# A routed expert layer: the first product of a routed tile in whole float32, with its expert's weights copied per tile by DMA

**Profile.** The page is one execution under the profiler, slowest core; times in us unless marked ns, Lnnn a source line. Parts: engine busy times, 40 slices in busy tenths (PEclk is TensorE's granted clock), DMA queues, the critical chain, the costliest instruction groups (busy, mean ns, idle before and its releaser), DMA issues.

```text
span 587.6 us, 11993 instructions
## 1 busy us (share of the span) xinstructions
PE 514.1 (87%) x3517; PEld 449.3 (76%) x3517; DVE 376.2 (64%) x1487; ACT 341.4 (58%) x1032; POOL 254.4 (43%) x275
## 2 busy tenths in 40 slices
PE   6566997997999899798998798998898989989990
PEld 6566786876778688777888786888787969879990
DVE  5876859676664875856775657586648584445462
ACT  4242575764655777355775365874457768778620
POOL 2064540177577500277300577000677017757164
PEclk9588999998999999999999799999899999999995
DMA  8932222433321220312220412121212135384142
GB/s 234 316 96 72 66 75 69 118 80 106 112 64 55 74 63 24 103 50 69 64 68 2 117 54 69 46 69 47 80 55 86 33 98 155 86 235 131 52 123 71
DMA packets 76572, 52.68 MB, mean 90 GB/s; under 512 B 5984, under 2 KB 72416, under 8 KB 76512
## 3 DMA queue, kind: packets, MB, share of 16 engines
q1 hardware_dynamic: 68320, 35.14, 20.9%
q0 software_dynamic: 8192, 16.79, 9.3%
HBM read 26.35 MB, written 25.56 MB: 88 GB/s over the span
## 4 chain that ended last, share of the span: by engine, by line
PE 56%; DVE 19%; issue 8%; POOL 7%; DMA 5%; ACT 4%; POOLq 0%; SPq 0%; DVEq 0%; ACTq 0%
PE ps L983 12%; PE ps L833 8%; PE ps L834 7%; PE ps L835 7%; POOL gath L654 5%; PE ps L1004 5%; PE ps L1051 4%; PE ps L1039 3%; POOL slots L641 3%; PE ps L999 2%; PE ps L907 2%; DVE stats L1111 2%; DVE x L1298 2%; DVE xg L1218 2%; PE ps L868 2%
## 5 line engine op out<-in xcount | busy, mean ns | idle before, releaser
L654 POOL DMA_INDIRECT gath<-slot_out,slot x128 | 123.7, 967 | 223.1 <-issue 170.9
L641 POOL DMA_INDIRECT slots<-xg,slot x128 | 127.3, 995 | 103.6 <-DVE slot L1272 65.5
L758 ACT ACTIVATE silu<-ps 128x256 f32<-128x256 f32 x248 | 95.6, 385 | 95.1 <-PE ps L835 94.1
L983 PEld LDWEIGHTS ps<-weights_out,hidT 128*128 128x128 f32 x736 | 107.8, 191 | 18.2 <-issue 5.7
L983 PE MATMUL ps<-weights_out,hidT 128*128 x736 | 113.7, 277 | 0.9 <-issue 0.4
L1312 DVE TENSOR_TENSOR hid<-silu,ps 128x256 f32<-128x256 f32 x184 | 76.7, 417 | 41.0 <-ACT silu L758 39.2
L833 PE MATMUL ps<-weights,rowsT_hi 128*128 x184 | 89.3, 485 | 9.6 <-DVE rowsT_lo L1085 9.2
L1085 DVE TENSOR_TENSOR rowsT_lo<-ps,rowsT_hi 128x128 fp32r<-128x128 f32 x184 | 52.9, 287 | 58.8 <-ACT rowsT_hi L780 58.0
L778 ACT COPY hidT<-ps 128x256 f32<-128x256 f32 x184 | 68.6, 373 | 24.1 <-PE ps L1004 18.3
L1004 PE MATMUL ps<-ident,hid 128*128 128x128 f32 x368 | 71.3, 276 | 5.7 <-DVE hid L1312 5.5
L834 PE MATMUL ps<-weights,rowsT_lo 128*128 x184 | 72.9, 396 | 0.0
(11 more groups left out here) (133 smaller groups left out, 966.6 us busy)
## 6 DMA issues: line engine op xcount, KB each, us to landing
xs<-slots SPq DMA_DIRECT2D x40, 256.0 KB, 3.1
slot_out<-yb SPq DMA_DIRECT2D x8, 768.0 KB, 4.6
slot_out<-yb SPq DMA_DIRECT2D x8, 704.0 KB, 4.6
slots<-yb SPq DMA_DIRECT2D x4, 512.0 KB, 6.2
slots<-xg,slot POOLq DMA_INDIRECT x128
gath<-slot_out,slot POOLq DMA_INDIRECT x128, 2.5
out<-x SPq DMA_DIRECT2D x8, 256.0 KB
x<-in_L_attn_x SPq DMA_DIRECT2D x3, 512.0 KB, 7.4
```

What stands on the lines that cost most here:

```text
L641: nc.gpsimd.indirect_dma_start(out=slots_d[u % 2][:, :], out_offset=bass.IndirectOffsetOnAxis(ap=slots[u % 3][:, k, t:t + 1], axis=0), in_ ...
L654: nc.gpsimd.indirect_dma_start(out=gath[:, u % 2, t, k, :], out_offset=None, in_=y_d[u % 2][:, :], in_offset=bass.IndirectOffsetOnAxis(ap= ...
L758: nc.scalar.activation(silu[:, i % 2, :], ps[:, MID_BANK + i % 2, 0:F], ACT.Silu).then_inc(silu_done, 1)
L983: last = nc.tensor.matmul(y_of(g), hidden_of(g, c), out_weights_of(g, c), start=c == 0, stop=c == FC - 1)
```

**Timings so far.**

| | before |
|---|---|
| median of three runs | 589.46 us (588.9 to 591.38) |
| the profiled execution's own time | 589.63 us |
| its span | 587.6 us |
| TensorE products, busy | 514.1 us (87%) |
| TensorE weight loads, busy | 449.3 us (76%) |
| VectorE, busy | 376.2 us (64%) |
| ScalarE, busy | 341.4 us (58%) |
| GpSimd, busy | 254.4 us (43%) |
| moved by DMA | 52.68 MB, 90 GB/s in the mean |
| granted TensorE clock, mean | 0.958 of full speed |
| chain of work that ended last | TensorE 56%, VectorE 19%, issue 8%, GpSimd 7%, DMA 5% |

**Computes.**

```python
def ffn(x):                                   # x: tokens x 128, after a layer norm
    scores = x @ router                       # 8 experts
    gates = sigmoid(top-2 of scores, -inf elsewhere).T
    routed_in = x[None] * gates[:, :, None]   # per expert
    h = silu(einsum('ead,edf->eaf', routed_in, w_in)) * einsum('ead,edf->eaf', routed_in, w_swiglu)   # f: 256
    out = einsum('eaf,efd->ead', h, w_out)
    shared = (silu(x @ w_in_shared.T) * (x @ w_swiglu_shared.T)) @ w_out_shared.T
    return shared + sum(out, axis=0)
x = x + 0.5 * ffn(layernorm(x))
x = x + attention(layernorm(x))               # causal, one head of 128
x = x + 0.5 * ffn(layernorm(x))
```

**Patch.** The expert weights stay in on-chip memory as whole float32, and the split into high and low parts at the start is gone. For each of the 184 routed tiles SyncE copies the owner's 128 x 512 block (256 KB), by an address from a register, into one of six buffers `own`. The first product is now four products of whole float32 with a piece of that block as stationary side and the transposed rows as moving side, so the hidden values come out already transposed: their two transposes, ScalarE's copy of them and the split of the rows go. A unit's results are stored in six pieces instead of two, and one sorted list sets the order of SyncE's loads, copies and stores.

```diff
 STORE_CUT = SLOT_TILES // 2 + 1
+STORES = ((0, 4), (4, 8), (8, STORE_CUT), (STORE_CUT, 16), (16, 20), (20, SLOT_TILES))
+STORES_HALF = len(STORES) // 2
 SMALL = (2 * F + F + 3 * D) // P
...
 TURNED_BUFS = 3
+HID_BUFS = 4
+OWN_BUFS = 6
 WIDE_BUFS = 6
...
+def load_place(u, c):
+    q, first = u * CHUNKS + c, tile_of_expert(u * SLOT_TILES + c * CHUNK)
+    if q < XS_BUFS:
+        return first - 5
+    v, d = divmod(q - XS_BUFS, CHUNKS)
+    return max(tile_of_expert(v * SLOT_TILES + min(SLOT_TILES, (d + 1) * CHUNK) - 1) - ROWS_LEAD + 1, first - 7)
+SP_ORDER = sorted(
+    [(load_place(u, c), "load", u, c) for u in range(LAST + 1) for c in range(CHUNKS)]
+    + [(tile_of_expert(n) - OWN_BUFS + 1, "own", n) for n in range(SLOT_TILES * (LAST + 1))]
+    + [(max(tile_of_expert(u * SLOT_TILES + j1 - 1) + 4, last_routed(u) - 8 + 2 * n), "store", u, n)
+       for u in range(LAST + 1) for n, (j0, j1) in enumerate(STORES)] + [(last_shared(LAST) - 6, "out", 0)])
...
         x = sb("x", [P, UNITS * T, D])
-        weights = sb("weights", [P, (E + 1) * W_EXPERT], F32R)
+        weights = sb("weights", [P, E, 2 * F])
+        own = [sb(f"own{i}", [P, 2 * F]) for i in range(OWN_BUFS)]
+        weights_shared = sb("weights_shared", [P, W_EXPERT], F32R)
         weights_out = sb("weights_out", [P, (E + 1) * O_EXPERT])
...
         silu = sb("silu", [P, 2, F])
-        hid = sb("hid", [P, 2, F])
-        rowsT_hi = sb("rowsT_hi", [P, TURNED_BUFS, P], F32R)
-        rowsT_lo = sb("rowsT_lo", [P, TURNED_BUFS, P], F32R)
-        hidT = sb("hidT", [P, TURNED_BUFS, F])
+        rowsT = sb("rowsT", [P, TURNED_BUFS, P])
+        hid = sb("hid", [P, HID_BUFS, F])
         wide = sb("wide", [P, WIDE_BUFS, 2 * P])
...
-                    sp.wait_ge(turned_ps, ROWS_TURN[tile_of_expert(chunk_end(q - XS_BUFS) - 1)] + 1)
+                    sp.wait_ge(turned_ps, chunk_end(q - XS_BUFS))
                 sp.dma_start(xs[q % XS_BUFS][:, 0:n, :], slots_d[u % 2][c * CHUNK * P:(c * CHUNK + n) * P, :]
...
-            def store_slots(u):
-                if u >= 2:
+            def store_slots(u, n):
+                if u >= 2 and n == 0:
                     for h in range(2):
                         sp.wait_ge(gathered[u % 2][h], 16 * K * T // 2 * (u // 2))
-                for c, (j0, j1) in enumerate(((0, STORE_CUT), (STORE_CUT, SLOT_TILES))):
-                    sp.wait_ge(y_done, SLOT_TILES * u + j1)
-                    sp.dma_start(y_d[u % 2][j0 * P:j1 * P, :].rearrange("(t p) d -> p t d", p=P), yb[:, j0:j1, :]
-                                 ).then_inc(y_stored[u % 2][c], 16)
+                j0, j1 = STORES[n]
+                sp.wait_ge(y_done, SLOT_TILES * u + j1)
+                sp.dma_start(y_d[u % 2][j0 * P:j1 * P, :].rearrange("(t p) d -> p t d", p=P), yb[:, j0:j1, :]
+                             ).then_inc(y_stored[u % 2][n // STORES_HALF], 16)
...
-            for u in range(LAST + 1):
-                for c in range(XS_BUFS if routed_next(u - 1) else 0, CHUNKS):
-                    load(u, c)
-                if routed_next(u):
-                    for c in range(XS_BUFS):
-                        load(u + 1, c)
-                store_slots(u)
-                if u == LAST - 1:
-                    store_out(0)
+            owners = {}
+            def load_own(n):
+                u, j = divmod(n, SLOT_TILES)
+                if j % CHUNK == 0:
+                    if j == 0:
+                        sp.wait_ge(owner_done, u + 1)
+                    _, values = nc.values_load_multi_w_load_instructions(
+                        owner[u % 3][0:1, j:min(j + CHUNK, SLOT_TILES)], engines=[sp.engine], min_val=0, max_val=E - 1,
+                        skip_runtime_bounds_check_because="a count of E comparisons, cut to E - 1 where it is made")
+                    for k, e in enumerate(values):
+                        owners[n + k] = e
+                if n == 0:
+                    sp.wait_ge(experts_in, 16 * (2 + FC))
+                if n >= OWN_BUFS:
+                    sp.wait_ge(mid_ps, tile_of_expert(n - OWN_BUFS) + 1)
+                sp.dma_start(own[n % OWN_BUFS][:], weights[:, :, :].rearrange("p e f -> p (e f)")[:, bass.ds(owners[n] * 2 * F, 2 * F)]
+                             ).then_inc(own_in[n % OWN_BUFS], 16)
+            for _, what, *args in SP_ORDER:
+                if what == "load":
+                    load(*args)
+                elif what == "own":
+                    load_own(*args)
+                elif what == "store":
+                    store_slots(*args)
+                elif what == "out":
+                    store_out(*args)
             store_out(UNITS - 3)
...
                 for c in range(2):
-                    sp.wait_ge(y_stored[i][c], 16 * UNITS)
+                    sp.wait_ge(y_stored[i][c], 16 * STORES_HALF * UNITS)
...
                 for c in range(2):
-                    pool.wait_ge(y_stored[u % 2][c], 16 * (u // 2 + 1))
+                    pool.wait_ge(y_stored[u % 2][c], 16 * STORES_HALF * (u // 2 + 1))
                 if u >= 2:
...
                 act.wait_ge(small_ps, 1)
-                nc.scalar.copy(mid_part(E, MID_HI), small_mid)
+                nc.scalar.copy(shared_mid(MID_HI), small_mid)
                 nc.scalar.copy(out_part(E), small_out).then_inc(small_hi, 1)
...
-            def weights_part(e):
-                act.wait_ge(experts_in, 16 * (2 + FC))
-                nc.scalar.copy(mid_part(e, MID_HI), raw_mid_of(e)).then_inc(experts_hi, 1)
...
                     if j in (0, STORE_CUT) and u >= 1:
-                        act.wait_ge(y_stored[(u - 1) % 2][j // STORE_CUT], 16 * ((u - 1) // 2 + 1))
+                        act.wait_ge(y_stored[(u - 1) % 2][j // STORE_CUT], 16 * STORES_HALF * ((u - 1) // 2 + 1))
                     nc.scalar.activation(yb[:, j, :], y_of(g), ACT.Copy, scale=0.5).then_inc(y_done, 1)
-                if slot == TURN and (i, g0) in TURN_OF_STEP:
-                    n = TURN_OF_STEP[i, g0]
-                    hidden, new = TURNS[n]
+                new = i + ROWS_LEAD
+                if slot == TURN and g0 <= new < g1 and TILES[new][1] == EXPERT:
+                    n = expert_no(new)
                     act.wait_ge(turned_ps, n + 1)
                     if n >= TURNED_BUFS:
-                        old_hidden, old_new = TURNS[n - TURNED_BUFS]
-                        if old_hidden is not None:
-                            act.wait_ge(y_ps, old_hidden + 1)
-                        if old_new is not None:
-                            act.wait_ge(mid_ps, old_new + 1)
-                    if hidden is not None:
-                        nc.scalar.copy(hidT[:, n % TURNED_BUFS, :], turn_bank(n, 0, F)).then_inc(hidT_done, 1)
-                    if new is not None:
-                        nc.scalar.copy(rows_of(new)[0], turn_bank(n, F, F + P)).then_inc(rowsT_hi_done, 1)
+                        act.wait_ge(mid_ps, tile_of_expert(n - TURNED_BUFS) + 1)
+                    nc.scalar.copy(rows_of(new), turned_of(new)).then_inc(rowsT_done, 1)
...
                         if expert_no(i) == 0:
-                            wait(experts_lo, E)
-                        wait(rowsT_lo_done, expert_no(i) + 1)
-                        hi, lo = rows_of(i)
+                            wait(experts_in, 16 * (2 + FC))
+                        n = expert_no(i)
+                        wait(own_in[n % OWN_BUFS], 16 * (n // OWN_BUFS + 1))
+                        wait(rowsT_done, n + 1)
                         if i >= 2:
                             wait(hid_done, i - 1)
-                        split_matmul(ps[:, MID_BANK + i % 2, :], hi, lo, mid_weights_of(i, MID_HI),
-                                     mid_weights_of(i, MID_LO)).then_inc(mid_ps, 1)
+                        for at in range(0, 2 * F, P):
+                            last = nc.tensor.matmul(ps[:, MID_BANK + i % 2, at:at + P], own[n % OWN_BUFS][:, at:at + P], rows_of(i),
+                                                    start=True, stop=True)
+                        last.then_inc(mid_ps, 1)
                 if slot == PRODUCTS and g0 <= i + 1 < g1 and TILES[i + 1][1] == EXPERT and TILES[i + 1][2] % CHUNK == 0:
...
                     else:
-                        wait(hidT_done, expert_no(g) + 1)
+                        wait(hid_done, g + 1)
                     if g > 1:
...
                     last.then_inc(y_ps, 1)
-                if slot == TURN and (i, g0) in TURN_OF_STEP:
-                    n = TURN_OF_STEP[i, g0]
-                    hidden, new = TURNS[n]
+                new = i + ROWS_LEAD
+                if slot == TURN and g0 <= new < g1 and TILES[new][1] == EXPERT:
+                    u, _, j = TILES[new]
+                    q, n = u * CHUNKS + j // CHUNK, expert_no(new)
                     if n >= 2:
-                        old_hidden, old_new = TURNS[n - 2]
-                        if old_hidden is not None:
```

(89 more changed lines are left out.)

**Predicted.** The prediction took TensorE to set the pace in the routed stretches. Gains of 7 (dense tiles), 7 (refill waits) and 2 us (last store), less 5 us for copies, gave 589.5 - 16 + 5 = 578 us, between 560 and 600.

**Effect.** Faster: a run takes 3.3% less time than it did.

The changed kernel takes 570.54 us (median of four runs, 569.52 to 571.63) beside 590.29 us for the kernel before: a ratio of 0.9667, 95% interval 0.9632 to 0.9702, so about 19.7 us are gone. The profiled execution took 571.63 us with a span of 569.9 us, 17.7 us less than the span before.

The account below looks back on a forecast made before the run.

Parts of the forecast that it names:

- Dense routed tiles: Routed stretches where TensorE sets the pace: a tile goes from 1.47 to about 1.43 us, some 7 us over 184 tiles.
- Waits where the pipeline refills: TensorE's waits for the rows' low half (9.2 us) and hidden values (5.5 us): 7 of these 14.7 us go.
- The last store: End of the program: the last store's final piece has 3 tiles for 11 before the last gather, gaining about 2 us.
- DMA traffic of the copies: 184 copies of 256 KB beside the existing DMA traffic: late rows and copies cost about 5 us.
- The way to the other side: Copies fill the DMA engines, dense tiles wait 0.2 us, scatters and gathers come later: about 603 us; chance of slower 0.28.
- the gain of 16: Whole kernel: forecast saving of 16 us from dense tiles, refill waits and last store, before the copies' 5 us cost.

**Why the prediction came out as it did.**

The main cause of the gain: work and short waits left the chain that feeds TensorE, and a unit's results are stored in smaller pieces. The rows had gone from ScalarE's copy through VectorE's subtraction to the first product; in the changed kernel TensorE needs only the copy. Putting back a copy on ScalarE and a subtraction on VectorE for every routed tile, the product's wait for that subtraction and the wait for the hidden values ahead of each row transpose raised the ratio to the kernel before from 0.9667 to 0.9861, 11.5 of the 19.7 us. Two stores instead of six besides raised it to 1.0024 (592.21 us beside 590.95): work, waits and stores together are worth 21.1 us. The denser tiles (4.4 us gained) and the copies (8.7 us lost, known to some 4 us either way) were still in that run. Taken as a sum, 21.1 + 4.4 - 8.7 = 16.8, and the other 2.9 of the 19.7 us have no run of their own.

- **Dense routed tiles (where TensorE is busy for 99% of the time): forecast a gain of 0.04 us per tile, 7 us in all.** The sign and the mechanism held, the size was too large. A dense tile went from 1.473 to 1.449 us, which over 184 tiles is 4.4 us. The four whole float32 products take 0.89 us for eight instructions, against 0.92 for the split product and the two transposes. Whole float32 is no gain by itself: in the old orientation, with the transposes kept, it made the dense tile 1.63 us and the kernel 15.4 us slower.

  A product of 512 columns took 0.86 us in whole float32, and each of the three reduced ones about 0.23. The Trainium skill, "FP8 and Floating Point Precision", section TensorE Precision Notes, says that true FP32 takes four passes through the array; the trace is near that, with 0.86 / 0.23 = 3.7.

- **Waits where the pipeline refills: forecast 7 of the 14.7 us of two listed waits, as the low half of the rows and the transposes that waited are gone.** The forecast was that the waits go with what waited. The one for the low half nearly did: 9.2 us became 2.4 us for ScalarE's copy. The one for the hidden values did not: it moved from their transposes to the first product and grew from 5.5 to 7.7 us, 1.9 and 2.9 us of them in a stop told of below. So 4.6 us of the two went by the traces, but 11.5 us came back when work and waits were put back. The term was mis-sized because it held the two waits alone and called most of the work that left ScalarE and VectorE harmless. In the six tiles behind each attention the kernel went from 11.0 to 9.7 us; the extra work alone made it 10.4 to 10.7, and TensorE's wait for VectorE brought it to about 11.2. So there the freed work and the shorter chain count about half each. In the whole time the extra work alone showed nothing (ratio 0.9668, 0.9637 to 0.9700); in its profiled run those tiles lost 3.3 us, and VectorE's one long wait for a gather, in the first two units, was 2.2 us shorter. How the 11.5 us divide between work, order of the queues and the hidden values is not settled: those intervals overlap.

- **The last store: forecast 2 us.** Right in mechanism and size for the end of the program. From the start of the last store to the first piece of the last gather it was 5.75 us before, 3.1 after, and 5.86 with two stores put back; that edit alone cost 2.5 us, with overlapping intervals. What the forecast left out is that stores earlier in the program count too when the waits are back: the same edit then cost 9.6 us by the ratios, of which the traces show 2.5 at the end and 4.9 in the first two units.

- **DMA traffic of the copies: forecast a cost of 5 us by late rows and copies.** The cost was there and, as measured, larger: with copies of a quarter of the size the kernel took 563.14 us, 8.7 us less by the ratios (some 4 to 13 by the intervals). The way that the forecast gave for it failed: no product of TensorE waited for a copy, though the DMA engines stood at 0.92, and its waits for rows were 4.8 us, for 4.9 before. How the cost comes about stays open.

  The largest difference between the two traces is a stop of 3.8 us in the second unit: VectorE waited for GpSimd's gather 2.77 us instead of 0.60 in its in-order queue, the hidden values stood behind, TensorE idled 2.93 us, and its granted clock fell to 0.50. But the copies' size is not what decides on that stop. With full copies, and the extra work back on ScalarE and VectorE, the gather landed 3.1 to 3.2 us after the start of its last piece, almost as with the quarter copies (3.0), and VectorE waited 0.5 to 0.7 us; in the kernel before, which has no copies, it landed after 3.55 us and VectorE waited 2.04.

  The Trainium skill, "DMA: Bandwidth & Descriptors", section Issuing engines are not separate DMA queues, says that DMAs started by different engines run on the same 16 DMA engines and interleave. No run here shows that SyncE's copies delay GpSimd's gather by this: it landed after 4.13 us in the changed kernel and after 3.06 us with the same copies and the extra work.

- **The way to the other side: full DMA engines, 0.2 us more per dense tile, 603 us.** The 603 us are not added up there: 0.2 us for every one of 184 tiles would be 37 us and, against the gain of 16, about 610. The engines did fill, but the tiles of the dense stretches kept 1.449 us, with either size of copy. That the six buffers hid the copies is likely, but fewer were not tried.

The forecast of 578 us lay 7.5 us above the measured 570.5, nearer than its largest term to its own measure, and that is luck: work, waits and stores were 12 us too small (9 for 21.1), against it the copies' cost 3.7 us too small (5 for 8.7) and the dense tiles 2.6 us too large (7 for 4.4). The removed split of the weights at the start was not tried by itself (the first routed tile began 1.0 us earlier). Nor was the new order of SyncE's loads, but TensorE's waits for rows, 4.9 us before and 4.8 after, leave it little room there.

**What to carry to other kernels.**

Where a stretch has TensorE busy for 99%, count issues: an operation that swaps 0.92 us of them for 0.89 is worth next to nothing there, and the gain must be looked for in the tiles behind a drain (six tiles behind each attention went from 11.0 to 9.7 us here). A wait need not go with the instruction that waited: look for the next one on the engine that needs the same result. A transfer that its consumer never waits for can still cost, 8.7 us here; but before a single long stop is put down to it, see whether other runs with the same transfer have the stop. When undoing two parts together costs more than both apart, look for one wait that both move.

**What the runs showed of the hardware.**

- An instruction of 128 float32 columns with its own weight load keeps a pace of 0.11 us: eight in 0.89 us, with TensorE's weight loads busy for 29.21 of 30 us.
- Copies of 256 KB within on-chip memory, in rows of 2 KB, landed in 2.8 us (median of all 184); in a routed stretch the DMA engines moved 302 GB/s in all, at a share of 0.92.
- After 2.93 us without work the granted TensorE clock was 0.50 from 134 to 136 us, the 1.2 GHz level, and the tile from 135.43 to 137.72 took 2.29 us and not 1.45; this wait cost more than its own length.
